# Six row normalisations of a transformer block move from DVE to GpSimd

**Trace summary.** One profiled execution on the slowest core, in us unless ns is written; L12 is line 12 of the kernel. 1 busy time (PEld: TensorE's weight loads), 2 busy tenths in 40 slices (PEclk: granted clock), 3 DMA queues, 4 the chain that ended last, 5 costly groups with the idle time before them and its releaser, 6 DMA issues.

```text
span 612.8 us, 8963 instructions
## 1 busy us (share of the span) xinstructions
PE 492.6 (80%) x2730; PEld 244.0 (40%) x2730; DVE 387.5 (63%) x855; ACT 266.4 (43%) x325; POOL 225.1 (37%) x186
## 2 busy tenths in 40 slices
PE   4668999899797789789477647889899999999800
PEld 2312333334342234333133111466566666666500
DVE  6998788877677677779266800378665665665500
ACT  7206486856654747657365346243122222211200
POOL 7110423331124433034410522225545555455332
PEclk9857999999897899989697788799999999999965
DMA  8330223321232311331321060123443433334222
GB/s 257 110 102 22 68 63 94 104 87 45 85 111 65 77 35 53 112 96 36 85 70 37 1 36 3 57 90 39 37 50 54 62 62 52 52 53 64 32 26 26
DMA packets 34971, 39.95 MB, mean 65 GB/s; under 512 B 12624, under 2 KB 28560, under 8 KB 34928
## 3 DMA queue, kind: packets, MB, share of 16 engines
q0 software_dynamic: 12544, 24.95, 21.0%
q1 hardware_dynamic: 22384, 14.44, 8.6%
HBM read 23.25 MB, written 9.76 MB: 54 GB/s over the span
## 4 chain that ended last, share of the span: by engine, by line
PE 44%; DMA 23%; DVE 19%; issue 6%; SPq 4%; ACT 2%; POOLq 0%; DVEq 0%; ACTq 0%
DMA out<-E,filled 17%; PE PV L1144 8%; PE WB L1074 7%; PE SC L1130 6%; SPq L379 4%; DVE mx L936 4%; PE WB L1060 4%; DMA WE<-nat 3%; PE WB L1095 2%; PE SC L1029 2%; PE SC L1031 2%; PE SC L1030 2%; DMA WE<-small 2%; DVE nat L922 1%; PE WB L1067 1%
## 5 line engine op out<-in xcount | busy, mean ns | idle before, releaser
L936 DVE TENSOR_REDUCE mx<-WB 128x1 f32<-128x512 f32 x256 | 164.0, 683 | 39.3 <-PE WB L1074 38.3
L666 ACT ACTIVATE E<-SC 128x1024 f32<-128x1024 f32 x128 | 125.9, 1020 | 100.0 <-PE SC L1130 99.6
L1074 PE MATMUL WB<-KS,WE 128*128 128x512 f16 x256 | 102.3, 426 | 41.2 <-DVE mx L936 15.3
L505 POOL TENSOR_TENSOR WE<-stage,WE 128x1024 f16<-128x1024 f32 x24 | 51.0, 2125 | 189.1 <-ACT stage L628 169.1
L1130 PE MATMUL SC<-WE,KS 128*128 128x512 f16 x256 | 82.6, 411 | 10.6 <-DMA WE<-small 8.1
L571 POOL DMA_INDIRECT out<-E,filled x39 | 61.8, 1585 | 78.3 <-ACT E L697 59.7
L1074 PEld LDWEIGHTS WB<-KS,WE 128*128 128x128 f16 x256 | 23.7, 102 | 129.6 <-DVE mx L936 59.6
L1144 PE MATMUL PV<-E,V 128*17 128x512 f32 x512 | 72.6, 641 | 0.6 <-ACT E L666 0.6
L1029 PE MATMUL SC<-WE,nat 128*128 x156 | 60.2, 386 | 5.5 <-DVE nat L989 4.8
L1030 PE MATMUL SC<-WE,nat 128*128 x156 | 60.1, 386 | 0.0
L1031 PE MATMUL SC<-WE,nat 128*128 x156 | 60.1, 386 | 0.0
(11 more groups left out here) (146 smaller groups left out, 727.3 us busy)
## 6 DMA issues: line engine op xcount, KB each, us to landing
stage<-in_w POOLq DMA_DIRECT2D x16, 512.0 KB, 4.4
stage<-in_wo POOLq DMA_DIRECT2D x8, 512.0 KB, 4.3
KS<-nat SPq DMA_DIRECT2D x96, 32.0 KB, 2.1
WE<-nat SPq DMA_DIRECT2D x96, 32.0 KB, 2.2
c<-in_ctxT POOLq DMA_DIRECT2D x4, 512.0 KB, 4.3
out<-X SPq DMA_DIRECT2D x4, 512.0 KB, 3.1
rows_by_token<-xn SPq DMA_DIRECT2D x4, 512.0 KB, 2.8
X<-in_x SPq DMA_DIRECT2D x1, 1536.0 KB, 9.9
```

What stands on the lines that cost most here:

```text
L505: nc.gpsimd.tensor_tensor(WE[:, e, 2 * m + 1, :], part_stage(n), WE[:, e, 2 * m, :], ALU.subtract).then_inc(s_wsplit, 1)
L666: nc.scalar.activation(E[:, n % 4, :, :], SC[:, n % 2, :, :], ACT.Exp, scale=SCORE_SCALE).then_inc(s_exp, 1)
L936: last = nc.vector.reduce_max(mx[:, g % 2, tt, (j % 2) * 2 + j // 2:(j % 2) * 2 + j // 2 + 1], src, AX_X)
L1074: last = nc.tensor.matmul(dst, QS[:, pair, P * tt:P * (tt + 1)], KS[:, pair, r, :], start=True, stop=True)
```

**Timings so far.**

| | before |
|---|---|
| median of 3 runs | 612.92 us (611.04 to 613.35) |
| the profiled execution | 615.65 us, its span 612.8 us |
| TensorE (PE) busy | 492.6 us, 80% of the span |
| DVE busy | 387.5 us, 63% |
| ScalarE (ACT) busy | 266.4 us, 43% |
| GpSimd (POOL) busy | 225.1 us, 37% |
| chain that ended last, by engine | PE 44%, DMA 23%, DVE 19%, issue 6%, SyncE's queue 4% |

**Task.**

```python
def _layernorm(x, axis=-1, eps=1e-05):
    m = jnp.mean(x, axis=axis, keepdims=True)
    v = jnp.var(x, axis=axis, keepdims=True)
    return (x - m) / jnp.sqrt(v + eps)
...
    q = jnp.einsum('btf,hfd->bhtd', x_to, Wq) + bq[None, :, None, :]
    k = jnp.einsum('bsf,hfd->bhsd', x_from, Wk) + bk[None, :, None, :]
    v = jnp.einsum('bsf,hfd->bhsd', x_from, Wv) + bv[None, :, None, :]
    scores = jnp.einsum('bhtd,bhsd->bhts', q, k) / jnp.sqrt(jnp.float32(DH))
    attn = jax.nn.softmax(scores, axis=-1)
    out = jnp.einsum('bhts,bhsd->bhtd', attn, v)
...
    gate_logits = jnp.einsum('ble,en->bln', x, gate_kernel)
    top_k_weights, top_k_indices = jax.lax.top_k(gate_logits, TOP_K)
    softmax_probs = jax.nn.softmax(top_k_weights.astype(jnp.float32), axis=-1)
...
    layer_w0 = jnp.einsum('ble,neh->blnh', x, w0_kernel)
    layer_w1 = jnp.einsum('ble,neh->blnh', x, w1_kernel)
    layer_mult = jax.nn.silu(layer_w0) * layer_w1
    intermediate = jnp.einsum('blnh,nhe->blne', layer_mult, wo_kernel)
    output = jnp.einsum('blne,bln->ble', intermediate, weights)
...
    x = x + jnp.tanh(g_xattn[0]) * _L0_xattn_ref(_layernorm(x, axis=-1), ctx_1024, ...)
    x = x + jnp.tanh(g_ffn[0]) * _L0_ffn_ref(_layernorm(x, axis=-1), ...)
```

**Modification.** The six normalisations of `xn` for batches 1 to 3 (first use) and for batches 0 to 2 (expert input) become GpSimd instructions, entered in GpSimd's job list at slots of their own. DVE still computes the inverse deviations and signals each with a new semaphore, on which GpSimd waits. The normalisation of batch 0's rows and that of batch 3's expert input stay on DVE. The waits that guard `xn` move along with the instructions.

```diff
@@ -177,6 +177,7 @@
         s_tanh = sem("gains_tanh_made")
         s_stats = sem("variances_ready")
         s_sqrt = sem("deviations_ready")
+        s_rstd = sem("inverse_deviations_ready")
         s_xn = sem("rows_normalised")
         s_xbo = sem("output_bias_added")
         s_fill = sem("work_bank_filled")
@@ -533,6 +534,30 @@
                     pool.wait_ge(s_zero, 16 * 3)
                 place_tile(t)
 
+            def normalise_rows(b, ready):
+
+                if ready is s_xn2:
+                    pool.wait_ge(s_fill, number["xt", min(b + 2, B - 1), 1] + 1)
+                    stored = b
+                else:
+                    pool.wait_ge(s_fill, number["xt", b - 1, 1] + 1)
+                    stored = b - 2
+                if stored > 0:
+                    pool.wait_ge(s_fill, number["xt2", stored - 1, 1] + 1)
+                    pool.wait_ge(s_rows, 16 * stored)
+                pool.wait_ge(s_rstd, 3 + b if ready is s_xn2 else 2)
+                for t in range(TT):
+                    n = TT * b + t
+                    last = nc.gpsimd.tensor_scalar(xn[:, t, :], X[:, n, :], mv[:, n, 0:1], rstd[:, n:n + 1],
+                                                   ALU.subtract, ALU.mult)
+                last.then_inc(ready, 1)
+
+            def normalise_first(b):
+                normalise_rows(b, s_xn)
+
+            def normalise_second(b):
+                normalise_rows(b, s_xn2)
+
             pad_keys(0)
             pad_keys(1)
             pool.wait_ge(s_xn, 1)
@@ -547,7 +572,10 @@
             jobs = [(low_slot(n), 0, low_part, n) for n in range(3 * NE)]
             for b in range(B):
                 if b:
+                    jobs.append((prepared(b) - 0.8, 0, normalise_first, b))
                     jobs.append((context_slot(b), 1, load_context, b))
+                if b < B - 1:
+                    jobs.append((input_slot(b) - 0.25, 0, normalise_second, b))
                 jobs.append((SLOTS * (b - 1) + 3, 2, output_bias, b))
                 if b < B - 1:
                     for t in range(TT):
@@ -727,6 +755,8 @@
                 step(last)
                 nc.vector.tensor_scalar(nw[:, 0, lo:hi], mv[:, lo:hi, 1], EPS, None, ALU.add).then_inc(ready, 1)
 
+            inverted = [0]
+
             def inverse_deviation(lo, hi, s_root, n):
 
                 dve.wait_ge(s_root, n)
@@ -735,20 +765,15 @@
                 step(nc.vector.tensor_tensor(a, r, r, ALU.mult))
                 step(nc.vector.tensor_tensor(a, a, v, ALU.mult))
                 step(nc.vector.tensor_scalar(a, a, -0.5, 1.5, ALU.mult, ALU.add))
-                step(nc.vector.tensor_tensor(r, r, a, ALU.mult))
+                nc.vector.tensor_tensor(r, r, a, ALU.mult).then_inc(s_rstd, 1)
+                inverted[0] += 1
+                dve.wait_ge(s_rstd, inverted[0])
 
             def normalise(b, ready):
 
                 if ready is s_xn2:
-                    dve.wait_ge(s_fill, number["xt", min(b + 2, B - 1), 1] + 1)
-                    stored = b
-                else:
-                    if b:
-                        dve.wait_ge(s_fill, number["xt", b - 1, 1] + 1)
-                    stored = b - 2
-                if stored > 0:
-                    dve.wait_ge(s_fill, number["xt2", stored - 1, 1] + 1)
-                    dve.wait_ge(s_rows, 16 * stored)
+                    dve.wait_ge(s_fill, number["xt2", b - 1, 1] + 1)
+                    dve.wait_ge(s_rows, 16 * b)
                 for t in range(TT):
                     n = TT * b + t
                     last = nc.vector.tensor_scalar(xn[:, t, :], X[:, n, :], mv[:, n, 0:1], rstd[:, n:n + 1],
@@ -891,12 +916,9 @@
                 if n and order[n - 1] == ("mt", 0, 0):
                     other_preparations()
                     inverse_deviation(TT, TILES, s_sqrt, 2)
-                for b1 in range(1, B):
-                    if n == unit_after(prepared(b1) + 0.1):
-                        normalise(b1, s_xn)
                 for b1 in range(B - 1):
                     if n == unit_after(input_slot(b1) - 0.3):
-                        second_normalise(b1)
+                        inverse_deviation(TT * b1, TT * (b1 + 1), s_sqrt2, b1 + 1)
                 if u == ("q", 0, 0):
                     pad_queries(1)
                 if u == ("q", 0, 1):
```

**Estimate beforehand.** The prediction took the chain of waits between TensorE and DVE, in lockstep over three PSUM banks, as the bound. Batch 1's -1.3 us and the expert inputs' +0.9 us gave -0.4 us, from 612.92 to 612.5 us, range 608 to 617.5.

**Outcome.** Change in run time: +2.4%.

The changed kernel takes 627.48 us (median of 4 runs, 623.42 to 629.07) against 612.32 us for the kernel before in the same comparison. The ratio is 1.0239, with a 95% interval of 1.0185 to 1.0292: about 15 us slower (11 to 18 by the interval). Its profiled execution took 627.14 us with a span of 624.3 us. The profiled execution of the kernel before was a long one for that kernel (615.65 us), so the two traces differ by 11.5 us of span and the medians by 15.2.

The account below looks back on a forecast made before the run.

Parts of the forecast that it names:

- The expert inputs lie on the path, and end later by GpSimd's excess: At the three expert inputs, where TensorE's transposes idled 8.9 us: GpSimd's operations plus hand-over take about 0.6 us longer each time.
- Four operations take 1.3 to 2.4 us, middle 1.8: GpSimd's price for an expert input's four normalising operations, from a 317 ns fill and a quarter (589 ns) of a sum.
- DVE, relieved, gives back perhaps half: At the expert inputs, DVE empties PSUM banks earlier, returning perhaps half the added time; +0.9 us remains for three.
- Batch 1's rows gain 1.3 us: At 51 us in the chain, GpSimd makes these rows earlier than backlogged DVE, so about 1.3 us goes.
- Batches 2 and 3 neither gain nor lose: Their rows are followed by a wait for the stacking transfers, 7.47 us at 211 us, so nothing was counted.
- The other side: 1 us for an operation, 620 us: At expert inputs, dearer GpSimd operations hold TensorE 8.4 us longer in three, less 1.3; slower by over 0.5%: chance 0.24.

**Why the prediction was wrong.**

The prediction was no difference, 612.5 us, and the kernel became 15 us slower. **The main cause is GpSimd's 1209 ns for each normalising operation at the three expert inputs, where TensorE stands and waits**: four of them take 4.83 us where DVE's four took 1.39, and TensorE's idle time there grew from 8.9 to 19.7 us. With the expert inputs alone on GpSimd the kernel took 625.92 us against 611.76; with GpSimd making only one of each four tiles, 611.99 us.

- *The expert inputs lie on the path, and end later by GpSimd's excess.* Right in kind. The hand-over was put at 0.1 to 0.2 us, and GpSimd began 0.19 us after DVE's last step.
- *Four operations take 1.3 to 2.4 us, middle 1.8.* This is the step that failed. The upper bound was a quarter of a two-input sum of 128x1024 (589 ns), though no row held a price for this form, one tensor input with two steps and two per-row operands. It costs 1209 ns, twice that bound, and a single instruction of 128x1024 with the two steps took 4.11 us against 2.36 us for the sum. So each expert input held TensorE 3.6 us longer instead of 0.6. The Trainium skill's GPSIMD Engine Reference, section 4.1 (Engine selection), has one-input elementwise work on GpSimd at roughly line rate. Here the trace disagrees for this form, 4.83 us against DVE's 1.39, and the measurement decides.
- *DVE, relieved, gives back perhaps half.* Also wrong. At batch 0's expert input DVE had cleared its two banks and then idled 7.34 us, since TensorE, which fills the banks, was the one that waited.
- *Batch 1's rows gain 1.3 us.* Right in direction, too small. Made at 43 us, as soon as the deviations were there, they let TensorE reach their transposition 1.5 us earlier (51.44 against 52.98 us), and DVE began to copy batch 1's first keys out of PSUM (to evacuate them) 2.9 us earlier (60.20 against 63.08).
- *Batches 2 and 3 neither gain nor lose.* Held for batch 2: the lead over the kernel before was 3.0 us there (its first keys were evacuated at 125.44 us against 128.46). It did not hold for batch 3 in the full change: GpSimd got to those rows at 206.28 us, behind a weight split and a load in its in-order list, and TensorE idled 4.55 us for them where it had idled 2.01. With the first uses alone on GpSimd the kernel was all the same no slower, 610.51 us (ratio 0.9967, its interval 0.9934 to 0.9999 ending just below 1), so this is no main cause.
- *The other side: 1 us for an operation, 620 us.* This was what happened, with 1.21 us for 1. With 1.21 us the same working gives about 622.5 us, so even this mechanism, rightly priced, stays about 5 us short of the 627.48 measured.

What stays open is the rest: TensorE's three waits account for 10.8 us, while the expert inputs alone cost 14.2 us (by the interval 11 to 18). The two profiles show where a part of the rest falls. From the statistics of batch 1's rows to the start of their transposition the changed kernel took 13.56 us against 9.93, and for batch 2 it took 12.43 us against 8.79: 3.6 us each, which is the longer wait. From there to the statistics of batch 2 it lost another 1.1 us, and from batch 2's transposition to batch 3's normalisation 0.8 us. TensorE's granted clock looked like the cause. In the 8 us after each of the three waits it was 1.00, 1.00 and 0.63 before (each row: window, its length, TensorE's busy time and matmuls, granted clock, DMA share, GB/s; a clock of 1.00 is 2.4 GHz throughout, 0.50 would be 1.2 GHz, and a value between is a mixture of the two levels):

```profile
168.24:176.24 8.00, 7.87 (x50) 1.00 0.24 80
256.70:264.70 8.00, 7.87 (x50) 1.00 0.32 93
324.31:332.31 8.00, 8.00 (x36) 0.63 0.20 69
```

and after the change:

```profile
167.21:175.21 8.00, 8.00 (x35) 0.69 0.20 70
263.77:271.77 8.00, 8.00 (x40) 0.75 0.25 73
336.08:344.08 8.00, 8.00 (x47) 0.79 0.20 69
```

TensorE had idled 2.32, 2.33 and 4.21 us ahead of the windows before, and 5.91, 5.95 and 7.84 us after the change. But with one tile of four on GpSimd (2.62, 2.61 and 4.49 us of idling) the clock was 0.79, 0.79 and 0.82 in the same places, and that kernel lost nothing. In the two stretches behind the transpositions of batches 1 and 2, where the 1.1 and 0.8 us were lost, the mean clock was 0.85 and 0.81 in the changed kernel against 0.88 and 0.83 before; in the kernel with the expert inputs alone on GpSimd it was 0.87 and 0.83, much as before. So a lower clock is seen in the changed kernel, but it is not shown to be the missing 3 us, and their cause stays open.

**What to carry to other kernels.**

Work moved off a busy engine is worth what the chain of waits gains, so ask for each moved piece who stands still for it: here the same operations gained up to 3 us where they could be made early, and cost 4 to 5 us for each expert input, where TensorE was already waiting. Take an engine's price for an operation from that very form on that engine; a quarter of some other operation is no upper bound, and where the page has no such row, the range has to reach as far as the dearest case. An in-order job list adds to the price: a piece waits for everything entered ahead of it.

**What was not expected of the hardware.**

- GpSimd's two-step operation on a 128x256 float32 tile took 1209 ns with two per-row operands, 1068 ns with two constants and 922 ns with one step and one per-row operand; with two steps and two per-row operands, 128x1024 in one instruction took 4106 ns.
- The maxima on DVE, which read PSUM, did not notice GpSimd's new work: nine of them took 5.47 us beside GpSimd's first four operations at 43 us, and 5.47 us at the same place before, where GpSimd computed nothing; the mean of all 256 was 682 ns after and 683 ns before. The Trainium skill's SBUF — State Buffer, under Who interferes with whom, says that this kind of reduction never contends with GpSimd on trn2; the trace agrees.
- Where both engines ran this operation at once, at least one of them was slower: in the kernel with one tile of four on GpSimd, GpSimd's operation had a median of 1486 ns instead of 1209, beside DVE's three in 1.13 us. In the kernel with the extra GpSimd operations, DVE's four beside GpSimd's 128x1024 took 2.10 us instead of 1.38, the slowest of them 1128 ns.
- In the kernel before, a DVE operation on 128x12 elements took 2347 ns, where the same line on 128x4 took 163 ns at the median; it ran beside GpSimd's 2.33 us sum at 40 us, and the next operation on 128x12, once that sum was done, took 0.17 us. No run here separated the two, so that the sum held it up is only argued.
